# Two layers of graph attention on one core: the last comparison of a chunk ahead of a copy, and layer 0's statistics behind the moves of layer 1's features

### What does this kernel compute?

```python
h = jnp.maximum(_layernorm(x), 0.0)
x = x + layer0(h, adj)
h = jnp.maximum(_layernorm(x), 0.0)
x = x + layer1(h, adj)
# layer0 (layer1: the same for each of 4 heads, and with a bias b in f)
f = jnp.einsum('bni,oi->bno', h, W)
e = leaky_relu((f @ a_src)[:, :, None] + (f @ a_dst)[:, None, :], 0.2)
e = jnp.where(adj == 0, -1e9, e)
out = jnp.einsum('bij,bjo->bio', jax.nn.softmax(e, axis=-1), f)
```

### What was edited?

In a phase of kind "AB", ScalarE's comparison for group 15 is no longer issued with group 12, behind EA (and, in a phase's last chunk, behind eight normalizations too). It is issued right behind the copy of the third head's sums, EB of head 2, which stands ahead of EA. On VectorE, in the features of phases 1 to 7, the order was: statistics of chunks 0 and 1, moves 0, moves 1, statistics 2, moves 2, statistics 3, moves 3. It becomes: moves 0, statistics 0, moves 1, statistics 1, moves 2, statistics 2, moves 3; statistics 3 follow the mean, behind the first chunk's parts.

```diff
@@ ScalarE, steps
+                        if i == HG - G - 1:
+                            last_compare, upto = [i2 for i2 in range(upto + 1, HG) if i2 in mine], HG - 1
                         if opening:
                             upto = {0: 1, 1: 3}.get(i, upto)
                         ahead[i] = [i2 for i2 in range(nxt, upto + 1) if i2 in mine]
+                        if i == HG - G - 1:
+                            ahead[i] = [i2 for i2 in ahead[i] if i2 not in last_compare]
                         nxt = max(nxt, upto + 1)
...
                         last.then_inc(S["b_moved"], 1)
+                        if h == H - 2:
+                            for i in last_compare:
+                                compare(kind, ph, c, i)
@@ VectorE, features
-                    if both:
-                        statistics0(0)
-                        statistics0(1)
-                    move_features(0)
-                    move_features(1)
-                    if both:
-                        statistics0(2)
-                    move_features(2)
-                    if both:
-                        statistics0(3)
-                    move_features(3)
+                    for t in range(NC):
+                        move_features(t)
+                        if both and t < NC - 1:
+                            statistics0(t)
                     maxima(kind, ph, 1)
                     shifted(kind, ph, 1)
                     enlarge(ph)
                     make_parts(ph, 0)
                     mean(kind, ph, 1)
                     for t in range(1, NC - 1 if both else NC):
+                        if both and t == 1:
+                            statistics0(NC - 1)
                         make_parts(ph, t)
```

### What does the profiler show before the change?

One profiled execution on the slowest core, in us unless ns is written; L12 is line 12 of the kernel. 1 busy time (PEld: TensorE's weight loads), 2 busy tenths in 40 slices (PEclk: granted clock), 3 DMA queues, 4 the chain that ended last, 5 costly groups with the idle time before them and its releaser, 6 DMA issues. The chain is left out here.

```text
span 2534.0 us, 56231 instructions
## 1 busy us (share of the span) xinstructions
PE 2239.9 (88%) x22198; PEld 1992.1 (79%) x22198; DVE 1902.8 (75%) x3342; ACT 1568.1 (62%) x3162; POOL 961.9 (38%) x1293
## 2 busy tenths in 40 slices
PE   5989999899998999989998899989999899996676
PEld 4877888878887888878888688877888778885665
DVE  2457877688775977768777787768877588775997
ACT  4016666676665866667666666667666586664565
POOL 2111444414444244432444234440544414441355
PEclk9999999999999999999999999999999999998899
DMA  7751344324442244332443224432443224201010
GB/s 127 92 70 27 61 74 73 40 43 75 73 64 47 39 75 74 55 60 35 72 72 52 55 47 77 76 33 56 75 71 66 47 35 68 55 18 25 31 35 22
DMA packets 196583, 145.14 MB, mean 57 GB/s; under 512 B 142944, under 2 KB 144096, under 8 KB 196320
## 3 DMA queue, kind: packets, MB, share of 16 engines
q1 hardware_dynamic: 177888, 107.98, 18.1%
q0 software_dynamic: 18432, 33.56, 16.1%
HBM read 191.50 MB, written 50.66 MB: 96 GB/s over the span
## 5 line engine op out<-in xcount | busy, mean ns | idle before, releaser
L624 ACT ACTIVATE shared<-Rb,w 128x512 int8<-128x512 f32 x1728 | 1094.4, 719 | 401.9 <-DVE shared L1121 393.5
L821 PE MATMUL accA<-S,shared 128*128 128x257 f32 x4096 | 950.8, 384 | 40.3 <-DVE shared L1049 32.9
L821 PEld LDWEIGHTS accA<-S,shared 128*128 128x128 f32 x4096 | 757.5, 190 | 146.0 <-DVE shared L1049 50.2
L850 PE MATMUL accB<-Sw,shared 128*128 128x130 f16 x7680 | 750.8, 220 | 109.7 <-DVE shared L1125 100.8
L856 PE MATMUL accB<-Sv,shared 128*128 128x130 f16 x7680 | 751.6, 221 | 0.0
L850 PEld LDWEIGHTS accB<-Sw,shared 128*128 128x128 fp8e4 x7680 | 520.5, 98 | 173.3 <-issue 145.6
L1049 DVE SCALAR_TENSOR_TENSOR shared<-Rb,w,mask 128x512 f32<-128x512 f32 x512 | 426.1, 847 | 187.6 <-PE accA L821 174.9
L456 POOL TENSOR_TENSOR shared<-shared 128x520 f32<-128x520 f32 x128 | 159.8, 1249 | 956.5 <-ACT shared L681 950.4
L856 PEld LDWEIGHTS accB<-Sv,shared 128*128 128x128 fp8e4 x7680 | 516.4, 98 | 0.0
L1121 DVE TENSOR_TENSOR shared<-shared,mask 128x512 uint32<-128x512 uint32 x432 | 331.2, 767 | 245.2 <-ACT shared L624 240.8
L1125 DVE TENSOR_TENSOR shared<-shared,mask 128x512 uint32<-128x512 uint32 x512 | 394.1, 770 | 11.6
(11 more groups left out here) (97 smaller groups left out, 1609.8 us busy)
## 6 DMA issues: line engine op xcount, KB each, us to landing
Rb<-R_dram SPq DMA_DIRECT2D x152, 256.0 KB, 3.6
adj_bytes<-in_adj POOLq DMA_DIRECT2D x128, 256.0 KB, 5.3
xb<-in_x SPq DMA_DIRECT2D x32, 512.0 KB, 3.9
out<-xb SPq DMA_DIRECT2D x32, 512.0 KB, 2.8
mask<-adj_bytes SPq DMA_TRANSPOSE x128, 4.4
shared<-in_W SPq DMA_DIRECT2D x2, 256.0 KB, 3.0
R_dram<-R_rows SPq DMA_DIRECT2D x8, 32.0 KB, 1.8
a_cols<-in_a SPq DMA_DIRECT2D x8, 0.2 KB, 10.9
```

The costliest lines, as they stand in the source:

```text
L624: last = nc.scalar.activation(cmp[:, slot, jj // 2, of_pair(jj % 2, 0, CI)], Rb[:, h, :], ACT.Sign, bias=w[1][:, JG * g + jj, h:h + 1], sc ...
L821: last = nc.tensor.matmul(accA[:, k, 0:F + 1], tiles[:, j % RING, k * P:(k + 1) * P], S0[:, j, 0:F + 1], start=j == 0, stop=j == NJ - 1)
L850: nc.tensor.matmul(acc[:, bank, col:col + NP], bits[:, g % BRING, 1, jj // 2, of_pair(jj % 2, k * P, P)], Sw[:, j, h, :, :].rearrange("p a ...
```

### How long did it take before?

| what | value |
|---|---|
| time, median of 3 | 2536.41 us (2533.54 to 2537.94) |
| the profiled execution's own time | 2535.8 us |
| its span | 2534.0 us |
| granted TensorE clock, mean | 0.978 |
| busy: PE / DVE / ACT / POOL | 88% / 75% / 62% / 38% |
| PE idle for DVE's S (L1125), in L850 accB | 100.8 us in 81 waits |
| PE idle for DVE's L1049 | 32.9 us in 24 waits |
| PE idle for DVE's moves L992 | 33.5 us in 14 waits, longest 5.1 |
| ACT idle for PE's L821 ahead of L662 | 222.4 us in 32 waits |
| one comparison of a group: 4 of L624, in the timeline | 2.55 us |
| L891 and L895 of one chunk, in the timeline | 1.37 and 0.38 us |
| granted clock from 1080 to 1092 us, from 1140 to 1320 us | 0.89, 1.00 |

### What was expected?

TensorE was taken to bound the kernel at 88% of the span, its stalls being waits for VectorE. Terms of 86 and 43 us, together 129 us, gave 2407 us, set to 2412 us for other waits; range 2385 to 2455 us.

### Did it help?

The changed kernel takes 2433.49 us (median of 4 runs, 2432.82 to 2437.43), the kernel before 2535.59 us in the same comparison. The ratio is 0.96, with a 95% interval of 0.9584 to 0.9617: faster by 102 us, or 4%.

A forecast was written before the change was run, and what follows sets the result against it.

The forecast's parts named there:

- waits that might come up elsewhere: Whole kernel: parts of the gain may turn into other waits, mostly for ScalarE's copies or the features' transposes; 2412 instead of 2407 us.
- The term of the chunk changes: Three chunk changes in each of seven phases: VectorE's lead of 4.6 us covers TensorE's waits of 4.1 us; 86 us gained.
- The term of the phase changes: Phase ends, seven phases: 2.7 + 3.5 + 2 - 2 = 6 us net each, 43 us gained together.
- the last group's bits: Phase's end: the comparison no longer stands behind eight normalizations, so TensorE's wait of 2.72 us goes.
- the first moves by the reordered statistics: Phase change: with statistics 0 and 1 behind the moves, the wait of 3.45 us for the first features goes.
- 2 us of clock: Phase change: the clock is 0.89 around the waits, so some 2 us more come back, an estimate.
- late statistics 3: Behind the mean, they end about when ScalarE wants chunk 3's normalization; 2 us charged there and before VectorE's first bits.
- The strongest way to the other side: Stalls return one event later; late statistics 3 hold the opening chunk 2 to 3 us in seven phases; about 2550 us; slower 0.03.

### Why the forecast of a gain was right, and which of its terms were not

The forecast was 2412 us, with 2385 to 2455 us as the range: a gain of 129 us by its terms, less 5 us for waits that might come up elsewhere. Measured are 2433.5 us, a gain of 102 us: the mechanism was right, and both terms were too large.

**The main cause.** The kernel became 102 us faster because ScalarE's comparison for the last group of a chunk moved into a stretch in which ScalarE stood idle, which let VectorE start on the next chunk 4.7 us sooner. TensorE had waited 1.7, 1.4 and 1.0 us for VectorE behind each of 21 changes of chunks; after, 0.8 to 1.2 us are left. From one copy of layer 0's sums to the next in the same phase, the 21 stretches took 1310.3 us before and 1234.5 us after: 76 us of the 102. With the comparison moved alone the kernel took 2399.6 us against 2537.5 us for its base; with the statistics reordered alone it took 2547.6 us. (These runs and the ones below read the adjacency untransposed; their base is the kernel before with the same edit, and the whole change with that edit took 2433.2 us.)

**It is VectorE's lead, and not ScalarE's filled time.** With the whole change, and VectorE alone held back 5.0 us at the end of chunks 0 to 2, the kernel took 2524.1 us, 91 us more than the whole change, and TensorE's waits were back (4.6 us in a chunk). ScalarE's list was the same and its comparison as early. VectorE was busy for 75% of the span before, which looks as if it had room, and still was what TensorE waited for: its idle time lay at the end of the chunk (6.85 us of waiting for the comparison) and its work at the start of the next.

**The term of the chunk changes was too large: 86 us forecast, 76 us measured.** The forecast set a lead of 4.6 us against waits of 4.1 us and took them all as covered. At the first of the three changes in a phase that nearly held: VectorE's lead was 5.5 us there, and the stretch became 4.05 us shorter. At the other two it became about 3.4 us shorter. For one of these, take as the clock's zero the start of ScalarE's copy of layer 0's sums, which TensorE sets. The masking of the last group (the first of its two bit operations) then began at +3.51 us before and at -1.23 us after, a lead of 4.74 us. The second bit operation of the next chunk's third group, for which TensorE waited 1.0 us, began at +19.83 us before and at +16.48 us after: 3.35 us were left, and 3.35 us is what this chunk became shorter (58.96 us instead of 62.31 us). The two rows, in the timelines of VectorE before and after:

```profile
1037.34 0.69 DVE L1125 TENSOR_TENSOR shared<-shared,mask 128x512 uint32<-128x512 uint32 x1
```

```profile
942.14 0.69 DVE L1127 TENSOR_TENSOR shared<-shared,mask 128x512 uint32<-128x512 uint32 x1
```

(The copies of layer 0's sums that they are counted from start at 1017.51 and 925.66 us.) The other 1.4 us of the lead went into VectorE's own operations, which now fell elsewhere against GpSimd's: the first bit operation of the last group took 1.13 us instead of 0.69 us, the update of the finished rows of layer 0 2.49 us instead of 1.66 us, and a small comparison of 4 columns 1.08 us instead of 0.16 us, while one of VectorE's own comparisons went the other way, 3.47 us and 1.67 us before, 2.61 us and 1.67 us after. That GpSimd is the cause is read from the overlap in the timelines and was not tested by a run.

**The term of the phase changes was too large, 43 us forecast and 27 us measured, and wrong in its parts.** The forecast took 2.7 us for the last group's bits, 3.5 us for the first moves by the reordered statistics and 2 us of clock, less 2 us for late statistics 3: 43 us in seven phases. The spans of the profiled executions differ by 103 us, of which 76 us are the chunk changes. The six changes between phases with both layers became 25 us shorter, 4.2 us each: TensorE stood 2.4 us less and was busy 1.9 us less for the same matmuls, near the 2 us that the forecast gave to the clock. The change behind phase 0, which has layer 0 alone, became 5.0 us longer (111.2 us instead of 106.3 us; with the comparison moved alone it took 106.2 us), because neither of the two waits was there to be cured and late statistics cost as much as elsewhere; the forecast had counted it as a gain. The other 7 us lie ahead of the first copy and behind the last. The step that failed in the parts is the credit of the 3.5 us to the reordered statistics. The comparison alone brought that wait down to 1.2 us, because VectorE had stood 10.8 us for the comparison at the end of a phase and now reached statistics 0 and 1 sooner. Two cures were counted for one wait, and the earlier one had done the work. The comparison alone is worth 138 us: 77 us at the 21 chunk changes, 56 us, 9.4 us each, at the six changes between phases with both layers, and 5 us at the end.

**Late statistics 3 cost 4.8 us a phase, not 2 us.** The forecast had them end about when ScalarE wants them, and at the change looked at they did: VectorE ended them at 1083.3 us, and ScalarE was ready at 1083.9 us. Two things were missed. GpSimd's four operations lie between the two, and they took 1.02 + 1.65 + 1.38 + 0.24 = 4.3 us in place of 0.23 + 0.23 + 1.04 + 0.20 = 1.7 us, while VectorE was in the midst of its long multiplications for the first chunks, so ScalarE stood 4.27 us. (By the 1.9 us that the four take with their gaps when VectorE does not multiply beside them, it would have stood some 1.6 us, an estimate.) And the wait that came of it, 4.5 to 4.9 us on TensorE's own path, cost clock as well: behind a wait of 4.49 us four matmuls of layer 0's features took 2.09 us, where twelve ahead of it had taken 3.00 us. Over the six later changes of phases the whole change (with the adjacency untransposed) had TensorE idle 2.4 us and busy 2.3 us more each than the comparison alone, at a granted clock of 0.95 to 0.98 instead of 1.00. With statistics 3 directly behind moves 3 and all else of the change in place, the kernel took 2400.0 us: 33 us less than the whole change. The reordering thus lost 34 us in the changed kernel, and lost 10 us by itself, where it still had a wait of 3.5 to 5.1 us to cure at most changes of phases.

The shared resource is told by the Trainium skill too. Its page "SBUF — State Buffer", section "SBUF: two separate sides", says that VectorE and GpSimd arbitrate for one pair of ports, that whoever starts first holds it for the whole instruction while the other is blocked, and that a VectorE operation with two inputs in SBUF counts against a GpSimd operation that reads SBUF. The trace agrees in kind for one operation: the first of GpSimd's, otherwise 0.23 us, takes 1.02 us and ends at 1084.5 us, as VectorE's multiplication of two SBUF operands of 1040 columns does (1.21 us, to 1084.4 us). The second, otherwise 0.23 us too, takes 1.65 us and runs on past the next such multiplication (to 1085.6 us) to the end of a conversion with one input (1086.2 us), which that sentence does not cover. No run here isolates the port.

**The strongest way to the other side** was that the stalls return one event later and late statistics hold the first chunk. The second half was true and cost 34 us; the first was not: behind the change of chunks 0.8 to 1.2 us remained of 4.1 us or a little more.

### What carries over to other kernels?

Read an engine's idle time by its place in the list, not by its share: a short operation behind a long wait can hold back another engine, even one that is idle 25% of the time, and through it the engine that bounds the kernel. Move it ahead of the wait if its inputs are there. Count the places at which each term of a sum applies: one of the seven changes of phases had none of the waits that were to go. When two edits aim at one wait, price the second with the first in place, best by running each alone: here the smaller edit had nothing left to win, and its side effect took a quarter of the gain. Work that others wait for, even 1.8 us of statistics with a few operations on another engine behind it, is dear between long operations: here it cost 34 us.

### What did the runs show of the hardware?

- Two one-input operations of GpSimd on 128x4 elements took 0.23 us each while VectorE was in its moves out of PSUM, and 1.02 and 1.65 us while VectorE multiplied and converted 128x1040 elements. The two two-input operations behind them went from 1.04 and 0.20 us to 1.38 and 0.24 us.
- The granted clock at a change of phases was 0.91 over 60 us (before) and 56 us (after) with a wait of TensorE of 3.5 or 4.5 us in it, and 1.00 over 51 us with no wait above 1.3 us. Taken from one phase's last copy of layer 0's sums to the next phase's first, it was 0.95 to 0.98 at the six later changes of the kernel after. TensorE's busy time over the whole span went from 2239.9 us (before) to 2216.2 us (after) and 2204.6 us (the comparison alone) for the same 22198 matmuls. In the kernel before, from less than 1 us behind a wait of 2.72 us four matmuls of layer 1 took 0.64 us instead of 0.39 us.
- A transfer that transposes in flight and an ordinary one of 256 byte pieces, both two chunks ahead of their use, gave the same time to within 0.14%.
